# Grouped key blocks in self-attention and folded values in cross-attention, in a transformer block on eight cores

## The diff under test

Self-attention goes through the key blocks in groups of two: four banks take the scores of a group, and the negated maxima are brought in by four products on 32-row strips (the maxima are written into the rows twice so that each strip holds them). One buffer holds the negated maxima, four instead of three hold probabilities, and two hold the rounded queries and keys. The order of the work on every engine is written out anew. In cross-attention the values are multiplied by the output weights beforehand (`fold_values`, in float32), so the turned probabilities are multiplied straight into the output rows; the block-diagonal values, the high and low parts of the outputs and of the output weights are gone. The high and low parts of the second feed-forward weights are made earlier.

```diff
-PROBS = 3
+PROBS = 4
 DVE_ADDS = (1, 7)
+GROUP = 2
...
-        self.q_hi, self.k_hi = at("q_hi", 51, [HALF], F32R), at("k_hi", 53, [N], F32R)
+        self.q_hi = [at(f"q_hi{u}", 57 - 6 * u, [HALF], F32R) for u in range(2)]
+        self.k_hi = [at(f"k_hi{u}", 59 - 6 * u, [N], F32R) for u in range(2)]
...
-        self.neg = [at(f"neg_max{u}", 111 + 2 * u, [HALF], F32R) for u in range(2)]
+        self.neg = at("neg_max", 111, [HALF], F32R)
...
-        self.probs = [at(f"probs{u}", 149 + 4 * u, [2, HALF]) for u in range(PROBS)]
+        self.probs = [at(f"probs{u}", kb, [2, HALF]) for u, kb in enumerate((149, 153, 157, 113))]
...
-        self.c_v = at("ctx_v", 97, [HP, P])
+        self.c_vt, self.v_turned = at("ctx_values_by_token", 97, [MID]), at("ctx_values_turned", 101, [HP, M])
...
-        self.cp_t = [at(f"cross_probs_turned{u}", 101 + 2 * u, [HALF]) for u in range(2)]
-        self.wo2_raw, self.wo2_hi, self.wo2_lo = at("wo2_raw", 117, [HP, D]), at("wo2_hi", 125, [HP, D], F32R), at("wo2_lo", 117, [HP, D], F32R)
+        self.cp_t = [at(f"cross_probs_turned{u}", 175 + 2 * u, [HALF]) for u in range(HP)]
+        self.wo2, self.folded = at("wo2_sb", 117, [HP, D]), at("values_times_wo", 125, [HP, D])
...
-            def score(p, kt):
-                u = p % 2
-                if kt == 0:
+            def scores(p, group):
+
+                if group == 0:
                     pe.wait_ge(*s.neg.at(p))
-                if p == 0 and kt < 2:
+                if p == 0 and group == 0:
                     pe.wait_ge(*s.v_read.at(2 * KT - 1))
-                if s.exp.due(p, kt - 1):
-                    pe.wait_ge(*s.exp.at(p, kt - 1))
+                if s.exp.due(p, GROUP * group):
+                    pe.wait_ge(*s.exp.at(p, GROUP * group))
+                for b in range(GROUP):
+                    for h in range(2):
+                        rows = slice(h * DH + b * QUARTER, h * DH + (b + 1) * QUARTER)
+                        nc.tensor.matmul(bank(2 * b + h), m.row_of_ones[rows], m.neg[rows], start=True, stop=False,
+                                         tile_position=(rows.start, 0))
                 rotated_rows = m.turned[p % 3]
-                for h in range(2):
-                    nc.tensor.matmul(bank(2 * (kt % 2) + h), m.row_of_ones[HEADS[h]], m.neg[u][HEADS[h]], start=True, stop=False)
-                for h in range(2):
-                    mm = nc.tensor.matmul(bank(2 * (kt % 2) + h), rotated_rows[HEADS[h], 1 + kt // QT, (kt % QT) * P:(kt % QT + 1) * P],
-                                          rotated_rows[HEADS[h], 0], start=False, stop=True)
-                mm.then_inc(s.score.sem, 1)
+                for b in range(GROUP):
+                    kt = GROUP * group + b
+                    for h in range(2):
+                        mm = nc.tensor.matmul(bank(2 * b + h), rotated_rows[HEADS[h], 1 + kt // QT, (kt % QT) * P:(kt % QT + 1) * P],
+                                              rotated_rows[HEADS[h], 0], start=False, stop=True)
+                    mm.then_inc(s.score.sem, 1)
...
             def sum_rows(p):
 
                 pe.wait_ge(*s.add.at(p))
+                if real(p + 3):
+                    pe.wait_ge(*s.z_read.at(p + 3))
+                if s.sum_read.due(p - 1):
+                    pe.wait_ge(*s.sum_read.at(p - 1))
...
-                        if real(t - 1):
-                            pv(t - 1, KT - 1)
-                    if t >= 0:
-                        score(t, step)
-                    else:
-                        values((t + 2) * KT + step)
+                    values((t + 2) * KT + step)
                     if t == -1:
                         for n in first_scans.get(step, ()):
                             scan(0, n)
-                    more = 0 <= t < HP - 1
-                    if more and step in scan_after_score:
-                        scan(t + 1, scan_after_score[step])
-                    if step and t >= 0:
-                        pv(t, step - 1)
-                    if more and step in scan_after_pv:
-                        scan(t + 1, scan_after_pv[step])
                     if step:
                         job(t, step)
-                    if more and step in scan_after_job:
-                        scan(t + 1, scan_after_job[step])
-
+
+            for t in range(HP):
+                more, rotates = t < HP - 1, real(t + 2)
+
+                if t and more:
+                    scan(t + 1, 0)
+                scores(t, 0)
+                if more:
+                    scan(t + 1, 1 if t else 0)
+                job(t, 0)
+                if t:
+                    pv(t - 1, KT - 1)
+                if not t:
+                    scan(1, 1)
+                job(t, 1)
+                if more:
+                    scan(t + 1, 2)
+
+                scores(t, 1)
+                if more:
+                    scan(t + 1, 3)
+                job(t, 2)
+                if not rotates:
+                    sum_rows(t - 1)
+                pv(t, 0)
+                pv(t, 1)
+                if more:
+                    scan(t + 1, 4)
+
+                scores(t, 2)
+                if more:
+                    scan(t + 1, 5)
+                if t and rotates:
+                    sum_rows(t - 1)
+                pv(t, 2)
+                pv(t, 3)
+                if more:
+                    scan(t + 1, 6)
+
+                scores(t, 3)
+                if more:
+                    scan(t + 1, 7)
+                pv(t, 4)
+                pv(t, 5)
+                if more:
+                    turn_top(t + 1)
+                pv(t, 6)
...
+            def turn_values():
+                pe.wait_ge(*s.cv_rows.at(0))
+                for h in range(HP):
+                    mm = nc.tensor.transpose(bank(3)[:, h * M:(h + 1) * M], m.c_vt[0:M, h * P:(h + 1) * P], m.ident[0:M, 0:M])
+                mm.then_inc(s.cv_turned.sem, 1)
+
+            def fold_values(pairs):
+
+                if pairs[0] == 0:
+                    pe.wait_ge(*s.wo2_in.at(0))
                     pe.wait_ge(*s.cv_read.at(0))
-                nc.tensor.matmul(bank(O_BANK), m.c_v[:, t], m.cp_t[t % 2][:], start=True, stop=True).then_inc(s.x_pv.sem, 1)
-
-
-            first, last, both = (0, 1), (2, 3), range(QT)
-            outputs_at = {HP - 4: ((last, (0,)),), HP - 3: ((first, (0,)), (last, (1,))), HP - 2: ((first, (1,)), (both, (2,))),
-                          HP - 1: ((both, (3,)),), HP: ((both, (4,)),), HP + 1: ((both, (5,)),)}
+                for p in pairs:
+                    for rows in HEADS:
+                        mm = nc.tensor.matmul(bank(4 + p // 2)[rows, (p % 2) * D:(p % 2 + 1) * D], m.v_turned[rows, p],
+                                              m.wo2[rows, p], start=True, stop=True)
+                if pairs[-1] == HP - 1:
+                    mm.then_inc(s.fold_mm.sem, 1)
+
+            def cross_output(p, tiles):
+                for j in tiles:
+                    mm = nc.tensor.matmul(acc(1, j), m.cp_t[p][:, j * P:(j + 1) * P], m.folded[:, p], start=(p == 0), stop=(p == HP - 1))
+                    if p == HP - 1:
+                        mm.then_inc(s.out_mm.sem, 1)
+
+
+            folds = {3: (0, 1, 2), 4: (3, 4, 5), 5: (6, 7)}
...
             for t in range(-AHEAD, HP + 2):
                 if real(t + 1):
                     cross_score(t + 1)
                 if real(t + AHEAD):
                     queries(t + AHEAD)
-                if t == min(outputs_at):
-                    pe.wait_ge(*s.wo2.lo.at(0))
-                for tiles, heads in outputs_at.get(t, ()):
-                    pe.wait_ge(*s.q_read.at(HP - 1))
-                    pe.wait_ge(*s.xo_lo.at(heads[-1]))
-                    output(1, tiles, heads)
+                if t + AHEAD == 1:
+                    turn_values()
+                if t + AHEAD in folds:
+                    fold_values(folds[t + AHEAD])
                 if real(t - 2):
-                    cross_outputs(t - 2)
+                    pe.wait_ge(*s.p_read.at(t - 2))
+                    if t == 3:
+                        pe.wait_ge(*s.q_read.at(HP - 1))
+                        cross_output(0, (QT - 1,))
+                    cross_output(t - 2, range(QT - 1 if t == 2 else QT))
                 if real(t - 1):
                     turn_probs(t - 1)
-            pe.wait_ge(*s.xo_lo.at(HP - 2))
-            output(1, range(QT), (HP - 2,))
-            pe.wait_ge(*s.xo_lo.at(HP - 1))
-            output(1, range(QT), (HP - 1,))
...
             read_outputs(HP - 1)
-            high(s.wo2, m.wo2_hi, m.wo2_raw)
             high_outputs(HP - 2)
             high_outputs(HP - 1)
+            act.wait_ge(*s.score.at(HP - 1))
+            high(s.w2, m.w2_hi, m.w2_raw)
             act.wait_ge(*s.ck_mm.at(0))
             copy(m.c_kt[:], banks[:, 2:4].rearrange("p h n -> p (h n)")).then_inc(s.ck_rows.sem, 1)
             act.wait_ge(*s.ck_turned.at(0))
```

(226 more changed lines are left out.)

43 lines of the change are left out of this document (16 added, 27 removed).

## What the kernel has to compute

```python
def _attn(xq, ctx, wq, wkv, wo, bo):          # 16 heads of 64
    q = _heads(xq @ wq)
    k, v = jnp.split(ctx @ wkv, 2, axis=-1)
    ...
    q, k = _rope(q, sq, cq), _rope(k, sk, ck)
    sim = jnp.einsum('bhnd,bhmd->bhnm', q, k) * DH ** (-0.5)
    a = jax.nn.softmax(sim, axis=-1)
    o = jnp.einsum('bhnm,bhmd->bhnd', a, v)
    ...
    return o @ wo + bo
...
attn_in = _adaln(x, cond, ln1_w, ln1_b, g1_w, g1_b, b1_w, b1_b)
x = _attn(attn_in, attn_in, sa_wq, sa_wkv, sa_wo, sa_bo) + x
cross_in = _adaln(x, cond, ln1_w, ln1_b, g1_w, g1_b, b1_w, b1_b)
ctx_n = _ln(context, ca_lnc_w, ca_lnc_b)
x = _attn(cross_in, ctx_n, ca_wq, ca_wkv, ca_wo, ca_bo) + x
ffn_in = _adaln(x, cond, ln2_w, ln2_b, g2_w, g2_b, b2_w, b2_b)
h = jax.nn.gelu(ffn_in @ ff_w1 + ff_b1, approximate=False)
x = h @ ff_w2 + ff_b2 + x
```

## The kernel as it stood

| what | value |
|---|---|
| time, median of 3 (lowest, highest) | 368.36 us (367.77, 368.46) |
| the profiled execution's own time | 367.62 us |
| its span, slowest core | 365.8 us |
| TensorE busy | 337.0 us (92%) |
| VectorE busy | 254.9 us (70%) |
| GpSimd busy | 183.2 us (50%) |
| ScalarE busy | 169.7 us (46%) |
| granted TensorE clock, all cores | 0.999 to 1.000 |

### Its profile

How to read it: one execution, slowest core, us unless ns; L and a number is a source line. 1 busy time by engine, 2 the same in 40 slices (tenths; PEclk the granted TensorE clock), 3 DMA queues, 4 the chain that set the end, 5 groups by cost and what they waited for, 6 DMA issues and landing times.

```text
span 365.8 us, 4548 instructions; the slowest of 8 cores (363.8 to 365.8 us)
## 1 busy us (share of the span) xinstructions
PE 337.0 (92%) x1655; PEld 185.1 (51%) x1655; DVE 254.9 (70%) x333; ACT 169.7 (46%) x228; POOL 183.2 (50%) x129
## 2 busy tenths in 40 slices
PE   0899998999999999999999988999899778999996
PEld 0767764434434334434434332332494556777796
DVE  3566567587696896896896778677864898735523
ACT  1344635436445445536545553677133535341751
POOL 1034233497596695793993993810201459761200
PEclk9999999999999999999999999999999999999999
DMA  6852011140231411111101108000650221000001
GB/s 172 278 165 89 29 57 43 52 165 30 73 128 60 146 57 60 58 30 60 59 4 55 58 8 252 1 29 3 144 145 29 101 87 45 0 2 0 0 2 57
DMA packets 17345, 25.91 MB, mean 71 GB/s; under 512 B 4638, under 2 KB 10910, under 8 KB 16940
## 3 DMA queue, kind: packets, MB, share of 16 engines
q1 hardware_dynamic: 17324, 25.64, 21.7%
HBM read 16.40 MB, written 0.58 MB: 46 GB/s over the span
## 4 chain that ended last, share of the span: by engine, by line
PE 66%; DVE 16%; POOL 7%; issue 4%; ACT 3%; DMA 2%; SPq 0%; DVEq 0%; POOLq 0%; ACTq 0%
PE banks L483 11%; PE banks L469 10%; PE banks L438 10%; PE banks L527 6%; PE banks L453 5%; DVE maxima L1001 5%; PE banks L422 5%; PE banks L467 4%; POOL sums L1197 3%; PE banks L686 3%; PE banks L696 3%; PE banks L584 2%; DVE turned L901 2%; DMA gate_weights<-in_gate_w 2%; PE banks L491 2%
## 5 line engine op out<-in xcount | busy, mean ns | idle before, releaser
L1197 POOL TENSOR_TENSOR sums<-sums,probs 128x512 f32<-128x512 f32 x70 | 104.8, 1517 | 35.4 <-DVE sums L901 28.5
L1001 DVE TENSOR_REDUCE maxima<-banks 128x2 f32<-128x1024 f32 x64 | 78.0, 1221 | 36.1 <-PE banks L453 36.0
L779 ACT ACTIVATE probs<-banks 128x1024 f32<-128x1024 f32 x64 | 65.5, 1023 | 53.6 <-PE banks L469 51.0
L483 PE MATMUL banks<-probs,values 128*64 128x512 f32 x256 | 69.0, 618 | 0.2
L469 PE MATMUL banks<-turned 64*128 64x512 f32 x256 | 65.3, 588 | 0.0
L1197 POOL TENSOR_TENSOR z_swap<-z_swap,sin 128x512 f32<-128x512 f32 x24 | 35.5, 1492 | 37.2 <-DMA z_swap<-z 37.2
L453 PE MATMUL banks<-k_hi,q_hi 64*128 64x512 f32 x128 | 35.0, 548 | 2.9 <-DVE maxima L1001 2.5
L483 PEld LDWEIGHTS banks<-probs,values 128*64 128x64 f32 x256 | 12.7, 134 | 43.9 <-issue 35.7
L453 PEld LDWEIGHTS banks<-k_hi,q_hi 64*128 64x128 f32 x128 | 11.8, 183 | 41.3 <-DVE maxima L1001 32.9
L467 PE MATMUL banks<-neg_max,row_of_ones 64*128 64x512 f32 x128 | 27.7, 430 | 1.2 <-DVE neg_max L901 1.2
L901 DVE TENSOR_TENSOR turned<-z_swap,z 128x512 f32<-128x512 f32 (+1 forms) x16 | 26.6, 1665 | 1.3 <-POOL z_swap L1197 1.3
(11 more groups left out here) (140 smaller groups left out, 594.8 us busy)
## 6 DMA issues: line engine op xcount, KB each, us to landing
z_swap<-z SPq DMA_DIRECT2D x16, 256.0 KB, 2.3
wqk_raw<-in_w_qk SPq DMA_DIRECT2D x8, 256.0 KB, 2.6
z_swap<-z SPq DMA_DIRECT2D x16, 128.0 KB, 2.0
w_raw<-in_ff_w SPq DMA_DIRECT2D x2, 1024.0 KB, 9.3
cross_z_swap<-cross_z SPq DMA_DIRECT2D x16, 128.0 KB, 2.1
divisor<-inv_d SPq DMA_DIRECT2D x14, 128.0 KB, 2.9
gate_weights<-in_gate_w SPq DMA_DIRECT2D x4, 256.0 KB, 6.4
wv_raw<-in_w_v SPq DMA_DIRECT2D x2, 512.0 KB, 8.5
```

The source lines that it names most:

```text
L483: mm = nc.tensor.matmul(bank(O_BANK)[HEADS[h]], m.v[:, kt, dims], m.probs[(p * KT + kt) % PROBS][:, h], start=(kt == 0), stop=(kt == KT - 1))
L779: nc.scalar.activation(m.probs[n % PROBS][:].rearrange("p h n -> p (h n)"), banks[:, 2 * (kt % 2):2 * (kt % 2) + 2].rearrange("p h n -> p ...
L1001: nc.vector.tensor_reduce(m.maxima[:, :, qt, half:half + 1], banks[:, scan_banks(p, n):scan_banks(p, n) + 2], AX.X, ALU.max) \
L1197: tensor = lambda out_, a, b, op: nc.gpsimd.tensor_tensor(out_, a, b, op)
```

## Timing with the edit

Change in run time: -1.8%.

The changed kernel takes 361.60 us (median of four, 361.42 to 361.92); the kernel before took 368.41 us beside it. The ratio is 0.982 (95% interval 0.9803 to 0.9837). The gain of 1.8% is clear of the noise, but it is about half of what was forecast, and it stays short of the 2% from which a change is called faster here: the outcome is "same", to which the forecast gave 0.02. The time lies 0.6 us above the upper end of the range. In some executions of the experiments and of the kernel before one die or both ran at a lower granted clock (0.88 to 0.97) and took some per cent longer; ratios and times leave them out.

The account below looks back on a forecast made before the run. The prediction took TensorE to bound self-attention. From 368.4 us it subtracted 8 for self-attention, 1.5 for the rounding moved off ScalarE's path and 4.5 for cross-attention's tail, giving 354.4; it predicted 354.5 us, range 348 to 361.

Parts of the forecast that it names:

- the main limit: Self-attention: TensorE bounds the kernel, busy 26.04 of the 26.40 us of one head pair.
- 0.3 us saved in each group of two key blocks: Self-attention on TensorE: cheaper negated-maximum products plus scores and values two in a row; 1.3 us a head pair, 10 in eight.
- a deduction for waits: Self-attention: 2 us taken back for new waits, as maxima still go one scan at a time; 8 us left.
- four strips of 32 rows: Self-attention, negated maxima: if four 32-row products overlap as the pairs do, a group pays about 0.45 instead of 0.68 us.
- scores and values that run two in a row: Self-attention on TensorE: running them two in a row saves perhaps 0.1 us more per group.
- 3 to 5 us of slack per pair: Self-attention: VectorE and GpSimd, busy 21.10 and 19.77 us in a head pair, keep this much slack.
- The tail: End of cross-attention, nearly all TensorE: output products fall from about 14.3 to 8.6 us; 4.5 us gained after a copy wait.
- one exposed copy: End of cross-attention: the wait for the last copy of turned probabilities, counted within the 4.5 us gain.
- The rounding of feed-forward weights that left ScalarE's path: Cross-attention: the 1.92 us rounding of the second feed-forward weights leaves ScalarE's path to the first query; 1.5 us gained.
- The part with the fold: Earlier part of cross-attention, paced by VectorE and GpSimd: the fold, about 4 us, costs little.

## Looking back

### Why the forecast gained twice too much

**The direction and the main limit were right.** TensorE bounds self-attention, and the change takes work from it. The time fell by 1.8%, or 6.8 us (368.41 to 361.60), where 14 us had been forecast: 8 in self-attention and 6 behind it. In the profiled executions about 3.2 us came from self-attention and 2.9 from the part between it and the feed-forward part.

**The step that failed: 0.3 us saved in each group of two key blocks, 10 us in the 32 groups of eight head pairs (8 after a deduction for waits).** Of the 0.3 us, 0.23 was to come from bringing in the negated maxima by four strips of 32 rows (0.45 us) in place of two pairs of products, each for two heads on 64 rows (0.68), and 0.1 from scores and values that run two in a row. The strips did cost what was forecast, 0.43 us. The 0.68 was wrong. It is twice the 0.34 us that such a pair costs in the last head pair, where it follows a value product. In the six pairs before the last two it mostly follows a scan (a rough score product from which the maxima are taken), of the same 64-row shape; there it cost 0.23 us, and two of them in a group 0.46 to 0.48. So the strips had hardly anything to save. In the last head pair, where the price held, a group did gain 0.38 us (4.60 us for two key blocks before, 4.22 after); the last two pairs gave 2.7 of the 3.2 us, the six pairs before them 0.5. Of the seventh pair's 1.6 us, 1.1 is less waiting for maxima.

**The main cause of the shortfall: the strips make their neighbours dearer, a cost that the forecast left out.** In the changed kernel a scan ahead of the strips took 0.43 us instead of 0.33, and the scores of a group with the scan behind them 2.15 instead of 2.03, against the same kernel with two pairs of 64-row products in place of the four strips. Per head pair, scans and scores went from 10.09 us before to 10.56, which took back the 0.34 us saved on the products of negated maxima and part of the 0.47 us saved by running value products two in a row. With the 64-row products put back into the groups, nothing else changed, self-attention took 199.3 us instead of 201.5, and the ratio to the kernel before was 0.9765 (0.9748 to 0.9783), against 0.982 (0.9803 to 0.9837) with strips. So the regrouping with its new order was worth 5.4 us in self-attention (204.7 to 199.3), more than the some 3 us (32 times 0.1) forecast for it, and the strips, which were to give some 7 us (32 times 0.23), took 2.2 away.

The Trainium skill ("TensorEngine Tiling (Array Packing)", Key Properties) says that changing the tiling mode drains TensorE. This case agrees: about 0.1 us at each change between 64-row and 32-row work. The table of the Trainium skill on the same page (Theoretical Speedup) names up to 4x for 32 rows and up to 2x for 64. Here four strips of 512 columns cost 0.43 us and two pairs of 64 rows 0.46, so going from two tiles to four gained 7% on the product and lost more around it. The measurement decides. The trace shows that the four strips do run side by side: their four products together take 0.50 us, one alone 0.49. What differs is the loading of weights: those of the strips are loaded only as their products start, those of a 64-row product behind a scan 0.22 us ahead, while the scan runs. That this late load is the whole price of the change of shape is likely but was not tried by itself.

**The second limit was nearer than busy time showed.** The forecast left VectorE and GpSimd 3 to 5 us of slack per pair and took back 2 us in all. With the products of negated maxima left out altogether, 32 x 0.43 = 13.8 us of TensorE's work went, and more around it; but self-attention became only 9.4 us shorter on the cores whose granted clock stayed at 1.00 (192.1 us; the whole kernel took 355.22 us, as the clock of its slowest cores was 0.99). In a middle head pair TensorE's work fell by 2.5 us and the pair by 1.3: its last scan then waited 1.2 to 1.6 us for VectorE, where it waited 0.3 in the changed kernel. The chain is the rotation of the next keys: DMA swap, 3.5 us on GpSimd, 2.2 us on VectorE, which takes scans in order. Its length counts, not the engines' busy share. This chain held back the 64-row variant too: its last scan waited 0.64 us.

**Cross-attention: the work was sized well, the chain was not.** The output products cost 1.79 us a pair (1.72 forecast). Two terms fell short.
- The tail was to give 4.5 us, with one exposed copy. From the fifth turning of probabilities to the feed-forward part the kernel took 22.5 us before and 19.2 after, 3.3 us less. TensorE waited 0.69 us in three pairs for ScalarE to copy the turned (transposed) probabilities, since turn, copy and products of one pair follow each other directly. With half of each pair's products held back to cover the copy, a pair took 2.26 us instead of 3.12, and the stretch became 1.6 us shorter.
- The rounding of feed-forward weights that left ScalarE's path was to give 1.5 us; the first query was read only 0.3 us earlier (24.16 us instead of 24.49 after the first product of the output projection). The low parts of these weights had moved to an earlier place on GpSimd as well. Beside that operation a rounding on VectorE took 0.89 us instead of 0.43; VectorE then came just behind the next GpSimd operation, and its last step ahead of the query took 1.71 us instead of 0.69. With the low parts put back late, the first query was read 1.5 us earlier than before the change (22.96 us), as forecast, and the stretch became 0.9 us shorter. So the 1.5 us were there, and the move of the low parts, which the forecast did not price, took most of them.

The Trainium skill ("SBUF — State Buffer", Who interferes with whom) says that VectorE and GpSimd contend for one shared pair of ports, which is an exclusive lock. The 1.71 against 0.69 us, behind a GpSimd operation that had begun 0.13 us earlier, agrees.

**The part with the fold was to cost little, but it was not free.** The fold is the multiplication of the values by the output weights. The first probabilities were turned 1.0 us later after the start of the stretch than before (40.30 against 39.28 us), although the first query came 0.3 us earlier; the fifth were 0.4 us later. That the fold is the cause is not shown: no run took it apart from the other changes in this part.

### What to carry to other kernels

Read the price of an instruction from start to start behind the neighbour that it will have, and in the stretch that repeats most often; a last round without the usual neighbours misprices it (0.34 here against 0.23). When a smaller tile shape is meant to pack more products side by side, count the changes of shape that it brings, and try the larger shape in the same order first. Beside busy shares, follow the longest chain between an engine's own instructions: here it took back 1.2 of the 2.5 us a pair by which TensorE's work could be made smaller.

### What was not expected of the hardware

- Four products of 32 rows and 512 columns cost 0.43 us, four of 64 rows (two pairs) 0.46 us: twice the packing, nearly the same time, although all four strips run side by side.
- A change between 64-row and 32-row products cost about 0.1 us on either side; a full-precision value product behind scores cost 1.01 us, behind another value product 0.86.
- A VectorE subtraction of 128 x 512 took 1.71 instead of 0.69 us when a GpSimd operation of 1.29 us had begun 0.13 us ahead of it.
